# Cross attentions of a two-layer decoder: the weighted sum of one chunk in every step, in place of two chunks in every odd step

### Which function is being tuned?

```python
# x: (16, 56, 512); ctx_4096: (16, 1500, 512); 32 heads of 16, 8 key/value heads
x = _layernorm(x + _L0_attn_ref(x, ...))
x = _layernorm(x + _L0_xattn_ref(x, ctx_4096, ctx_4096, Wq, Wk, Wv, Wo))
x = _layernorm(x + _L0_ffn_ref(x, ...))
x = _layernorm(x + _L1_attn_ref(x, ...))
x = _layernorm(x + _L1_xattn_ref(x, ctx_4096, ctx_4096, w_q, w_k, w_v, w_out, mask_SxS2_bk0))
x = _layernorm(x + _L1_ffn_ref(x, ...))

# the two cross attentions; in layer 1 the mask is applied to the scores first
scores = jnp.einsum('bhqd,bhkd->bhqk', q, k) * scale      # 56 queries x 1500 keys, 32 heads
probs = jax.nn.softmax(scores, axis=-1)
out = jnp.einsum('bhqk,bhkd->bhqd', probs, v)
```

### Which lines change?

The weighted sum of chunk `k - 2` is computed in every step `k`, where before those of `k - 3` and `k - 2` were computed in each odd step. In steps 0 and 1 it is chunk 10 or 11 of the half before. The order of the chunks, their operands and their number stay as they are.

```diff
                             mm.then_inc(m_ps, 1)
-                        if k % 2 == 1:
-                            for back in (3, 2):
-                                if k >= back:
-                                    pv_step(o, i, u, h, k - back)
-                                elif h == 1:
-                                    pv_step(o - 1, i, u, 0, k - back + NCH)
-                                elif not first:
-                                    pv_step(o - 1, i - (1 - u), 1 - u, 1, k - back + NCH)
+                        if k >= 2:
+                            pv_step(o, i, u, h, k - 2)
+                        elif h == 1:
+                            pv_step(o - 1, i, u, 0, k - 2 + NCH)
+                        elif not first:
+                            pv_step(o - 1, i - (1 - u), 1 - u, 1, k - 2 + NCH)
```

### Where does the old version spend its time?

One profiled execution on the slowest core, in us unless ns is written; L12 is line 12 of the kernel. 1 busy time (PEld: TensorE's weight loads), 2 busy tenths in 40 slices (PEclk: granted clock), 3 DMA queues, 4 the chain that ended last, 5 costly groups with the idle time before them and its releaser, 6 DMA issues. The chain is left out here.

```text
span 2574.2 us, 53837 instructions
## 1 busy us (share of the span) xinstructions
PE 2176.0 (85%) x22810; PEld 1309.8 (51%) x22810; DVE 1459.3 (57%) x2220; ACT 1176.8 (46%) x2332; POOL 141.0 (5%) x174
## 2 busy tenths in 40 slices
PE   6999999998992888888867888888539999999966
PEld 4666666666660333333335666666404555555433
DVE  4344254344343888888714444444347777777636
ACT  3343343343330788888831222222107777777721
POOL 1011011011000000000000000000000000000000
PEclk9999999999995999999988999998759999999986
DMA  7545445455425233333260000000162333333120
GB/s 271 180 140 180 159 162 176 140 176 177 125 103 112 56 89 74 84 74 84 52 212 9 18 19 18 18 18 10 24 115 49 73 72 73 73 71 66 38 85 29
DMA packets 149736, 238.29 MB, mean 93 GB/s; under 512 B 77480, under 2 KB 91544, under 8 KB 149496
## 3 DMA queue, kind: packets, MB, share of 16 engines
q1 hardware_dynamic: 149496, 234.86, 33.6%
HBM read 151.56 MB, written 79.07 MB: 90 GB/s over the span
## 5 line engine op out<-in xcount | busy, mean ns | idle before, releaser
L1567 DVE TENSOR_REDUCE xa_mxp<-xa_mps 128x2 f32<-128x1000 f32 (+1 forms) x704 | 785.8, 1147 | 223.7 <-PE xa_mps L1409 174.5
L1526 ACT ACTIVATE xa_p<-xa_sps 128x448 f32<-128x448 f32 (+1 forms) x1536 | 751.1, 541 | 323.5 <-PE xa_sps L1462 311.1
L1462 PE MATMUL xa_sps<-xa_qst,xa_kst 50*128 50x224 f16 (+2 forms) x3072 | 358.6, 264 | 68.3 <-ACT xa_p L1526 66.2
L1409 PE MATMUL xa_mps<-xa_kst,xa_qst 48*128 48x500 f16 (+3 forms) x1536 | 296.5, 399 | 99.0 <-DMA xa_kst<-xa_const 88.6
L1448 PE MATMUL xa_ops<-xa_p,xa_v 128*32 128x224 f32 x6144 | 369.7, 359 | 0.0
L1462 PEld LDWEIGHTS xa_sps<-xa_qst,xa_kst 50*128 50x128 f16 (+2 forms) x3072 | 167.6, 98 | 338.2 <-ACT xa_p L1526 301.4
L1448 PEld LDWEIGHTS xa_ops<-xa_p,xa_v 128*32 128x32 f32 x6144 | 164.4, 109 | 156.8 <-issue 54.4
L285 DVE SCALAR_TENSOR_TENSOR kv_klo<-kv_kps,kv_khi 128x500 f16<-128x500 f32 x96 | 65.2, 679 | 297.1 <-ACT kv_khi L240 297.1
L213 PE MATMUL kv_vps<-kv_whi,kv_clo 128*128 128x256 f16 (+1 forms) x768 | 217.5, 283 | 2.1 <-issue 2.1
L213 PE MATMUL kv_vps<-kv_whi,kv_chi 128*128 128x256 f16 (+1 forms) x768 | 218.0, 284 | 1.2
L213 PE MATMUL kv_vps<-kv_wlo,kv_chi 128*128 128x256 f16 (+1 forms) x768 | 217.9, 284 | 0.0
(11 more groups left out here) (170 smaller groups left out, 2453.0 us busy)
## 6 DMA issues: line engine op xcount, KB each, us to landing
kv_ctx<-in_ctxT SPq DMA_DIRECT2D x64, 750.0 KB, 9.4
scr_v<-kv_vout SPq DMA_DIRECT2D x32, 824.0 KB
xa_v<-scr_v SPq DMA_DIRECT2D x32, 824.0 KB
scr_k<-kv_khi SPq DMA_DIRECT2D x64, 375.0 KB
xa_kst<-scr_k SPq DMA_DIRECT2D x64, 281.2 KB, 4.0
xa_kst<-scr_k SPq DMA_DIRECT2D x32, 562.5 KB
scr_k<-kv_klo SPq DMA_DIRECT2D x32, 375.0 KB
scr_x<-sa_x SPq DMA_DIRECT2D x16, 256.0 KB
```

What stands on the lines that cost most here:

```text
L1409: mm = pe.matmul(mps[bank][row:row + n, 512 * r:512 * r + NP], qst[ut][b:b + CR, a0, cols], kst[ut][b:b + CR, a0, keys(part)], start=True, ...
L1462: mm = pe.matmul(sps[(n + r) % SR][0:rows_of(k), s * QG:(s + 1) * QG], kst[u][b:b + KR, a0, ch], qst[u][b:b + KR, a0, :], start=True, stop ...
L1526: nc.scalar.activation(p[0:rows, n % PR, :], sps[n % SR][0:rows, 0:QP], ACT.Exp).then_inc(p_sb, 1)
L1567: return nc.vector.tensor_reduce(dst, src, AX.X, ALU.max)
```

### How long did it take before?

| | |
|---|---|
| median of 3 runs | 2578.84 us (2576.21 to 2583.64) |
| the profiled execution's own time | 2575.98 us |
| its span | 2574.2 us |
| TensorE, matmuls busy | 2176.0 us (85%) |
| VectorE busy | 1459.3 us (57%) |
| ScalarE busy | 1176.8 us (46%) |
| mean granted TensorE clock | 0.924 |

### Did it help?

New time over old: 0.9957, so close to no change.

The kernel after takes 2568.95 us (median of 8 runs, 2566.41 to 2572.09) against 2581.14 us before (2576.21 to 2583.64): a ratio of 0.9957, 95% interval 0.9946 to 0.9968, so 12.2 us or 0.43% less. The profiled execution spans 2567.4 us.

What follows compares the result with a forecast made beforehand. Layer 0 was taken as limited by the order, with no engine full, layer 1 by TensorE's own work. From 2578.8 us, 26 saved in layer 0 and 7 net added in layer 1 gave 2560 us, range 2536 to 2588.

Steps and rivals of the forecast that it cites:

- ScalarE runs dry in the long block, TensorE idles in turn: Layer 0: two sums hold TensorE 0.89 us while ScalarE runs dry; TensorE then idles 0.42 us before the scores.
- 5 to 6 points of idle time back, 26 us: Layer 0: of the 15% beyond VectorE's 85% busy share, 5 to 6 points return, 26 us of the 462 us stage.
- VectorE's reductions limit next: Layer 0 after the change: steps take about 1.0 us, and VectorE's reductions, busy 85%, become the next limit.
- 180 further blocks at 0.10 to 0.15 us, 22 us: Layer 1: 15 windows x 2 halves x 6 extra blocks, each costing TensorE 0.10 to 0.15 us, add about 22 us.
- 10 us of waits won back, 5 us in the last window: Layer 1: hidden TensorE waits for ScalarE return some 10 us; the last window, without maxima to compute, saves about 5 us.
- The other side: Layer 1 blocks cost over 0.2 us (+36 us and more), layer 0 regains some 15: about 2595 us; slower by over 0.3%: 0.17.
- its doubt on layer 0: Layer 0 gets only some 15 us back: its first weighted sum waits for the output copy and VectorE's reductions hold the banks.

Runs made afterwards that it cites:

- the order with the split block: Against the kernel before, both layers: in odd steps the first weighted sum stands ahead of the maxima job, the second behind it; 2633.15 us, ratio 1.0207.

### Why was the prediction right in its result, and where its terms missed?

Forecast were 2560 us, 26 us saved in layer 0 and 7 us lost in layer 1. Measured were 2568.95 us, 29.0 us saved and 18.8 us lost. The main cause of the small gain is that weighted sums spread over all steps keep both TensorE and ScalarE at work in layer 0 (stage 466.6 to 437.6 us), while the further blocks cost TensorE some 0.2 us each in layer 1, where it has little idle time to pay with (531.1 to 549.9 us). Changed in layer 0 alone the kernel took 2547.4 us, changed in layer 1 alone 2596.0, against 2580.1.

In what follows a step computes the scores of one chunk of keys, two exponentials' worth; a job is the matmuls for the row maxima that stand in 11 of the 12 steps of a half; a block is a run of weighted-sum matmuls. Layer 1 has 30 halves with jobs, and the change adds 6 blocks to each. An ordinary pair of steps has jobs of full width and no transposes.

- **Layer 0: ScalarE runs dry in the long block, TensorE idles in turn.** Right. An ordinary pair of steps took 1.00 + 0.51 + 0.89 = 2.40 us. The 1.00 is not TensorE's work, which fills about half of it, but the time of the two exponentials (0.99) that free a bank. After the change a step needs 0.51 + 0.52 = 1.03 us, so both engines are nearly full: TensorE is busy 253.8 of 260 us. With the two sums kept in odd steps but parted by the maxima's job, the stage took 491.4 us, and with three sums in every third step 506.9. So what helps is the even spread over steps; short blocks in a lumpy order make it worse.
- **Layer 0: 5 to 6 points of idle time back, 26 us.** The measured 29.0 of 466.6 us are 6.2 points. But the step that led there, that VectorE's reductions limit next, was wrong, so the size came out near partly by luck. With the reductions cut to half of their columns the stage shrank from 437.6 to 435.2 us only. What holds it is TensorE, the ends of its 12 blocks in each half included.
- **Layer 1: 180 further blocks at 0.10 to 0.15 us, 22 us.** This term was too small: it came to about 38 us, 0.21 for each block. The estimate took 0.20 us for each of the four rounds of matmuls in a block of two sums, which left 0.09 of 0.89 us for its end. Blocks of one, two and three sums last 0.52, 0.90 and 1.28 us until the next matmuls start, so a sum takes 0.38 us and a block's end 0.14: 25 us for 180. The forecast said that entering a block may cost as much again, and priced next to nothing for it. It costs 0.09 us where it parts matmuls that ran together: a block starts 0.30 us after the second matmul of a job, where that one starts 0.21 us after the first. The order with the two sums kept in odd steps and parted by the job, in which no wait changes, shows both together: an ordinary pair took 3.05 us in place of 2.81. After the change twelve steps took 17.48 us against 16.75, 0.73 more, net of the waits below: three ordinary pairs lose 0.03 to 0.05 us each, steps 8 and 9 lose 0.13, steps 10 and 11 0.22, and steps 4 and 5, in which the transposes stand next to a block, 0.24. Over 30 halves this is 22 us net.
- **Layer 1: 10 us of waits won back, 5 us in the last window.** About 16 and 3. In the first step of an ordinary pair the scores stood 0.39 us behind the second matmul of a job, 0.18 of it a wait for ScalarE; after the change it is gone, and 3 x 0.18 x 30 = 16 us. The last window went from 27.6 us (first scores 2430.75, last 2458.3) to 24.6 (2428.75 to 2453.3). The sum of the terms is then +38 - 16 - 3 = +19, the measured 18.8.
- **The other side: over 0.2 us for a block, little gain in layer 0, 2595 us.** Its price for a block came true (0.21 us, +38 us). What kept the kernel away from 2595 us is the 16 us of waits won back, and that layer 0 gained in full. One part of its doubt on layer 0 is visible: the first weighted sum of a half now waits for the output copy, and its step takes 1.22 us where its neighbours take 1.03 (1203.42 to 1204.64, timeline of the kernel after). At one such step in each of 32 halves that is at most 6 us of the stage. No run took this wait away, so the figure is read from the timeline alone.

Why a block's end costs 0.14 us is best seen where it does not: with the maxima's job between the two sums, the one job whose weights are 32 columns wide, as the sums' are, starts 0.40 us after the block, and the jobs with weights 128 wide 0.52 us after. So about 0.12 us go with the change of the weights' width and little with the block itself. The weight loads of the kernel before show the same. Between jobs and scores, all 128 wide, a load starts ahead of its matmuls (2205.04 for 2205.13); at the block, 32 wide, load and matmuls start together, after the job:

```profile
2205.04 0.20 PEld L1409 LDWEIGHTS xa_mps<-xa_kst,xa_qst 104*128 104x128 f16 x2
2205.13 0.59 PE L1409 MATMUL xa_mps<-xa_kst,xa_qst 104*128 104x500 f16 x2
...
2206.65 0.54 PEld L1448 LDWEIGHTS xa_ops<-xa_p,xa_v 128*32 128x32 f32 x16 [0.41 <-issue]
2206.65 0.96 PE L1448 MATMUL xa_ops<-xa_p,xa_v 128*32 128x224 f32 x16
```

The Trainium skill, page "TensorEngine Tiling (Array Packing)", section "Tiling Modes", says that changing the tiling mode, unlike going to another tile of the same mode, drains TensorE. By that rule the trace agrees: 0.12 us at a change of width, next to nothing without one. No run varied the width by itself, so it is argued that the drain is the mechanism, or the load that is no longer hidden behind matmuls; the cost of a block is measured.

### What carries over to other kernels?

When TensorE feeds another engine through few banks, write down its work step by step: each step lasts as long as the longer of TensorE's work in it and the other engine's, and the steps' excesses do not average out across a queue of three banks. Side work (here the weighted sums) belongs in the steps that fall below the floor, in equal portions; three of them at once made even the stage with spare time on every engine 40 us longer. Where TensorE is already full, do the opposite: keep matmuls of one shape together, since each change of the weights' width costs some 0.1 us. Two stages of one kernel can want opposite orders, and one flag of the layer was worth 2547 against 2569 us here.

### What was unexpected of the hardware?

- A block of f32 weighted sums, 32 columns wide, costs 0.38 us for each chunk and 0.14 us once ahead of matmuls 128 wide, for one, two and three chunks alike (0.52, 0.90 and 1.28 us).
- In the order with the split block, two rounds of 500 columns in 32-wide weights take 0.43 us up to the next 32-wide matmuls (2216.41 to 2216.84), and in 64-wide weights 0.55 us up to the same kind of block:

```profile
2204.78 0.62 PE L1409 MATMUL xa_mps<-xa_kst,xa_qst 104*64 104x500 f16 x4
2205.33 0.58 PE L1448 MATMUL xa_ops<-xa_p,xa_v 128*32 128x224 f32 x8
```

- An engine at 92% of a stage was not its limit: with VectorE's work cut until it was busy 58%, the stage was 0.5% shorter.
- The start of layer 0's first reduction, behind code that no kernel here changes, lay anywhere from 814.1 to 822.3 us in the four profiles of the kernels before and after, with full and with short reductions. Differences of some 8 us between the spans of two single profiles say nothing; lengths of stages do.
